# Where masked key copies get their zeros, when ScalarE loads its tables, and the slots of two kinds of transposes, in an eight-stage kernel on eight cores

## The chip, the cores and the metric

The kernel runs on the eight cores of one Trainium2 chip. Each core computes one of the eight sequences from start to end with the same program and its own copy of the parameters in its memory; the cores exchange nothing. The metric is the device time of the slowest core in microseconds (us). Each core has TensorE (PE: matrix products, with PEld for its weight loads), VectorE (DVE), ScalarE (ACT), GpSimd (POOL) and SyncE (SP, which here only issues DMAs and waits), and 16 DMA engines that serve the queues of SP and ScalarE.

## The reference

The input is x of 8 sequences x 512 positions x 128 features. Eight layers follow each other, and behind each x becomes the layer norm of x plus the layer's result:

```python
x = L0_attn_X                                   # (8, 512, 128)
x = _layernorm(x + attn0(x))    # 16 heads of 8, layer norm ahead, half-rope, biases, adds x once more
x = _layernorm(x + ffn0(x))     # 8 experts, top 2, hidden 352, silu(x w1) * (x w3) -> w2
x = _layernorm(x + attn1(x))    # 16 heads of 8, causal, alibi, temperature 2, biases
x = _layernorm(x + ffn1(x))     # silu(w1 x) * (w2 x), two layers of 512 with exact gelu, w3
x = _layernorm(x + attn2(x))    # one head of 128, rope, causal
x = _layernorm(x + ffn2(x))     # a shared expert of 128 and 8 of 64, top 2, silu gate
x = _layernorm(x + attn3(x))    # 16 heads of 8, rope, causal, output bias
x = _layernorm(x + ffn3(x))     # 8 experts of 512, top 2, gelu by tanh, biases
```

An attention with heads is, for each head,

```python
scores = jnp.einsum('bhqd,bhkd->bhqk', q, k) / jnp.sqrt(jnp.float32(DH))
attn = jax.nn.softmax(scores, axis=-1)
ctx = jnp.einsum('bhqk,bhkd->bhqd', attn, v)
```

## The kernel before

One program on each core goes through a first block and eight phases, each a block of its own: no engine starts the next block before all engines have ended the one before. In the profile the phases are told by the first letter of a buffer's name (a_ for an attention, m_ for a mixture of experts, f_ for the second FFN).

**The first block** (L2065 to L2101) clears constants and issues the first loads: SP's queue brings x, the identity, w_out, b_out and the head mask, ScalarE's queue gamma, b_qkv, w_qkv and the rope tables of the first attention. Meanwhile TensorE multiplies zeros by zeros (`keep_clock_up`, L70 to L73); such idle products stand at many places where TensorE would wait.

**attention_phase** (L76) is used for the first, second and last attention (a0, a1, a3); a0 alone normalises x first, into x_in. The 512 positions are four tiles of 128. The start is a chain: four transposes of x_in on TensorE (L241), a copy out with gamma on ScalarE (xT, L410 or L413), the projection to q, k and v (L351), and the bias, added by TensorE from two rows, a high part by ScalarE (b_hi, L407) and a low part by VectorE (b_part, b_parts, L540 and L542). In a0 the maker of x_in is VectorE (L532) behind GpSimd's 1/std (rstd, L480).

The 16 heads are four groups of four. In q_cat and k_cat a head has 32 columns, which hold high and low parts of its 8 numbers; VectorE and GpSimd (L487 to L495) fill them. A group's 128 columns are transposed on TensorE (L241, four transposes for keys, four for queries) and copied out to kT and qT. A product for one head needs the keys with all other heads' rows at zero: `k_maskT[g][:, j, :]`, 128 x 512 for each of the four heads j. For group 0 these come from multiplications by head_mask. For groups 1 to 3 GpSimd clears the whole buffers (L482, three memsets of 128 x 2048), and SP copies the head's 32 rows from kT by DMA (L227), twelve copies in a phase, each waiting for the zeros (`rows_cleared`) and for kT.

After that the work goes by slots. A slot holds one "max fill" (scores q.k into one of three banks, L278, whose row maxima VectorE takes, L612) and, LAG slots later, one "exp fill" (transposed scores with the maximum shifted in through q_shiftT, L278, exponentiated by ScalarE, L468), and behind these the products with v. LAG is 12 in a0 (64 slots) and 10 in the causal a1 and a3 (48 slots). Between the fills, at slots that tables give, stand: the transposes of key and query groups 1 to 3 (`TRANSPOSE_AT`); the second query transposes of each pair of heads, which carry the shift (bank TURN, copied out at L462), at slots 10, 18, 26, ... in a0 and 8, 14, 20, 26, 32, ... in a1 and a3; and the transposes of a finished group's output (`back_at`, from outT, L454, also into bank TURN), at slots 35, 51, 70 and 89 in a0 and 30, 42, 57 and 71 in a1 and a3.

```python
TRANSPOSE_AT = (4, 7, 9) if not causal else (4, 6, 7)
back_at = [out_at[g] + (4 if out_at[g] + 4 < TAIL else 7) for g in range(NG)]
```

**The other phases** are written in the same way, without slots: experts0_phase (first FFN, m0; ScalarE's copies c_rows at L956, Silu at L988, high parts of weights ahead of them at L939), ffn1_phase (Silu, two layers of Gelu at L1734 and behind), attention2_phase (transposed input copied at L1889), experts2_phase (Silu at L1238) and experts3_phase (Gelu by tanh at L1503). All of them are in-order streams, one for each engine, with semaphores between; no scheduler changes the order. The code names no table of ScalarE's functions; the loads seen in the trace are put in by the compiler ahead of the first activation that needs one.

## Time and profile before

| | |
|---|---|
| median of 3 runs | 530.23 us (526.73 to 530.55) |
| profiled execution | 530.08 us |
| its span (slowest core) | 528.4 us |
| spans of the eight cores | 522.7 to 528.4 us |
| TensorE busy | 459.8 us (87%) |
| VectorE, ScalarE, GpSimd busy | 60%, 52%, 35% |
| instructions | 8756 |

The span runs from the first to the last instruction of a core in the profiled execution; all times of rows below are counted from its start, on the slowest core. Busy shares are means over all stages. In a row, the text in square brackets is the engine's idle time just before the instruction and what ended it.

### The profile page before, as it was taken

How to read it: one execution, taken by the hardware profiler on the slowest of the kernel's cores; microseconds unless marked ns; L12 is line 12 of the kernel's file. 1: busy time of each engine (PE TensorE's matmuls, PEld its weight loads, DVE VectorE, ACT ScalarE, POOL GpSimd, SP SyncE). 2: the span in 40 equal slices, each digit the busy share in tenths (PEclk: the TensorE clock that was granted, in tenths of full speed). 3: DMA queues.
4: the chain of work that ended last, by engine and by line, in shares of the span. 5: the costliest groups of instructions: out<-in, count | busy, mean ns of one | idle time of the engine just before them, and what ended most of it. 6: DMA issues, size and time to landing. Idle time of an engine off the chain costs nothing. (4 is left out here: it accounts for less than half of the span.)

```text
span 528.4 us, 8756 instructions; the slowest of 8 cores (522.7 to 528.4 us)
## 1 busy us (share of the span) xinstructions
PE 459.8 (87%) x2284; PEld 290.3 (55%) x2284; DVE 316.1 (60%) x633; ACT 276.1 (52%) x508; POOL 183.8 (35%) x214
## 2 busy tenths in 40 slices
PE   5779999798999779998878989888799998789993
PEld 2555444364677547655457645554676554556662
DVE  4677773367999656664352145663665513696985
ACT  1167767276875227656276212651475551955761
POOL 6240000047798242023233010444422230253660
PEclk9789999977999988999999998788788888869997
DMA  3016900000000001700000020000055000000000
GB/s 90 0 44 188 306 33 0 1 1 2 1 1 0 2 0 44 232 6 1 1 2 1 1 76 0 1 1 0 11 180 191 1 2 1 1 0 2 0 2 20
DMA packets 7847, 19.10 MB, mean 36 GB/s; under 512 B 2516, under 2 KB 5088, under 8 KB 7160
## 3 DMA queue, kind: packets, MB, share of 16 engines
q1 hardware_dynamic: 7364, 17.82, 11.1%
q10 hardware_dynamic: 436, 0.73, 0.6%
q8 instruction: 21, 0.34, 0.3%
q14 instruction: 26, 0.21, 0.1%
HBM read 15.92 MB, written 0.26 MB: 31 GB/s over the span
## 5 line engine op out<-in xcount | busy, mean ns | idle before, releaser
L612 DVE TENSOR_REDUCE a_maxima<-a_banks 128x1 f32<-128x512 f32 (+1 forms) x160 | 96.9, 634 | 48.9 <-PE a_banks L302 33.9
L468 ACT ACTIVATE a_probs<-a_banks 128x512 f32<-128x512 f32 (+2 forms) x160 | 82.4, 569 | 39.4 <-PE a_banks L278 36.4
L278 PE MATMUL a_banks<-a_k_maskT,a_qT 128*128 128x512 f32 (+1 forms) x192 | 73.5, 413 | 3.0 <-DVE a_maxima L612 1.8
L278 PE MATMUL a_banks<-a_q_shiftT,a_k_maskT 128*128 128x512 f32 (+1 forms) x192 | 68.1, 398 | 3.0 <-ACT a_q_shiftT L462 2.4
L278 PEld LDWEIGHTS a_banks<-a_k_maskT,a_qT 128*128 128x128 f32 x192 | 39.3, 207 | 30.5 <-issue 29.3
L514 POOL TENSOR_SCALAR_AFFINE_SELECT a_probs<-a_probs 128x128 f32<-128x128 f32 (+1 forms) x84 | 27.4, 330 | 77.6 <-ACT a_probs L468 76.4
L1530 POOL TENSOR_TENSOR m_hid_lo<-m_gelu,m_hid_hi 128x512 fp32r<-128x512 f32 x23 | 32.7, 1438 | 37.2 <-DVE m_hid_hi L1582 21.9
L336 PE MATMUL a_banks<-a_probs,v_heads 128*32 128x512 f32 (+3 forms) x384 | 41.0, 518 | 1.0 <-POOL a_probs L514 1.0
L278 PEld LDWEIGHTS a_banks<-a_q_shiftT,a_k_maskT 128*128 128x128 f32 x192 | 36.2, 203 | 8.6 <-issue 7.1
L1007 POOL TENSOR_TENSOR m_up<-m_gate,m_up 128x512 f32<-128x512 f32 x21 | 29.8, 1425 | 7.4 <-ACT m_gate L988 7.4
L302 PE MATMUL a_banks<-mask_qk_sb,ident_b_sb 128*128 128x128 bf16 x128 | 30.4, 242 | 0.0
L1503 ACT ACTIVATE m_gelu<-m_hid_bank,m_b_sb 128x512 f32<-128x512 f32 x32 | 21.7, 684 | 14.1 <-PE m_hid_bank L700 10.4
L999 POOL TENSOR_TENSOR m_w_lo<-weights,m_w_hi 128x384 fp32r<-128x384 f32 x20 | 25.1, 1264 | 11.4 <-ACT m_w_hi L939 6.6
L517 POOL TENSOR_TENSOR a_rstd<-a_var_eps,neg_half 128x4 f32<-128x4 f32 x3 | 3.1, 1023 | 74.4 <-DVE a_var_eps L63 74.4
L698 PE MATMUL m_out_bank<-m_hid_hi,m_w_hi 128*128 128x512 f32 x51 | 22.2, 435 | 7.4 <-POOL m_hid_lo L1530 3.3
L73 PE MATMUL a_banks<-zeros 128*128 128x512 bf16 x100 | 27.3, 409 | 0.3 <-PEq L2065 0.3
L241 PE MATMUL a_banks<-ident_sb,q_cat 128*128 128x128 f32 x144 | 24.4, 297 | 3.1 <-DVE a_qk_tmp L602 3.1
L1040 DVE TENSOR_TENSOR m_hid_lo<-m_up,m_hid_hi 128x512 fp32r<-128x512 f32 x22 | 24.2, 1108 | 0.9 <-ACT m_hid_hi L962 0.9
L962 ACT ACTIVATE m_hid_hi<-m_up 128x512 fp32r<-128x512 f32 x22 | 13.9, 631 | 15.0 <-PE m_out_bank L700 12.4
L241 PEld LDWEIGHTS a_banks<-ident_sb,q_cat 128*128 128x128 f32 x144 | 18.0, 152 | 5.5 <-issue 5.1
L462 ACT ACTIVATE a_q_shiftT<-a_banks 128x512 fp32r<-128x512 f32 x24 | 14.4, 602 | 12.5 <-PE a_banks L241 12.1
L699 PE MATMUL m_out_bank<-m_hid_lo,m_w_hi 128*128 128x512 f32 x51 | 20.9, 409 | 0.0
(366 smaller groups left out, 1000.1 us busy)
## 6 DMA issues: line engine op xcount, KB each, us to landing
weights<-in_m_w SPq DMA_DIRECT2D x1, 4224.0 KB, 16.5
weights<-in_m_w SPq DMA_DIRECT2D x2, 2048.0 KB, 13.2
a_k_maskT<-a_kT SPq DMA_DIRECT2D x36, 64.0 KB, 2.0
weights<-in_f_h SPq DMA_DIRECT2D x2, 1024.0 KB, 9.4
weights<-in_m_w SPq DMA_DIRECT2D x1, 960.0 KB, 6.3
a_tables<-in_rope ACTq DMA_DIRECT2D x1, 512.0 KB
a_tables<-in_rope SPq DMA_DIRECT2D x1, 512.0 KB, 4.5
a_tables_sb<-in_a_tables SPq DMA_DIRECT2D x1, 512.0 KB
```

Source lines behind the costliest of these rows:

```text
L73: nc.tensor.matmul(bank, const["zeros"][:, 0:P], const["zeros"][:, :], start=True, stop=True)
L241: m = nc.tensor.transpose(by_tile(bank)[:, t, :], tiles[t], ident[:, :])
L278: return nc.tensor.matmul(out, lhs, rhs, start=True, stop=not mask_follows)
L302: m = nc.tensor.matmul(bank[:, at + t * P:at + k_len[t]], ident_b[:, :], mask_qk[:, :], start=False, stop=True)
L336: m = nc.tensor.matmul(banks[R * j:R * j + R, ACC, S - lens[kt]:S], v_heads[:, kt, g * HG + j, :], probs[:, n % RING, i * lens[kt]:(i + 1) ...
L468: nc.scalar.activation(probs[:, n % RING, 0:len(some) * lens[kt]], banks[:, st_bank[n], 0:len(some) * lens[kt]], ACT.Exp, scale=exp_scale) ...
L514: nc.gpsimd.affine_select(first, first, pattern=[[0, len(some)], [1, P]], compare_op=ALU.is_ge, fill=0.0, base=0, channel_multiplier=-1).t ...
L612: V.tensor_reduce(maxima[pair % 2][:, t, first:first + len(some)], banks[:, S1[n % 3], 0:len(some) * k_len[t]].rearrange("p (j k) -> p j k ...
L999: nc.gpsimd.tensor_tensor(w_parts[1][:, k % WRING, :], raw[:, k, :], w_parts[0][:, k % WRING, :], ALU.subtract).then_inc(w_lo_pool, 1)
L1007: nc.gpsimd.tensor_tensor(up[k % RING][:, :], gate[k % RING][:, :], up[k % RING][:, :], ALU.mult).then_inc(gated_done, 1)
L1040: V.tensor_tensor(hid[k % HRING][1][:, :], up[k % RING][:, :], hid[k % HRING][0][:, :], ALU.subtract).then_inc(hid_lo, 1)
L1530: nc.gpsimd.tensor_tensor(lo[:, :], gelu[i][:, :], hi[:, :], ALU.subtract).then_inc(lo_by_pool, 1)
```

## The change

Five things change.

- Zeros: GpSimd's three memsets of k_maskT go. SP, at the start of each attention_phase, issues three DMAs of 128 x 2048 zeros each from the constant `zeros` in SBUF, and then waits for all three where it waited for the memset.
- Tables: nine `preload_act_table` calls stand in ScalarE's stream, and with them the compiler puts in no load of its own. Exp is loaded in the first block behind ScalarE's DMA issues, at the end of m0, ffn1 and m2; Silu at the end of a1, in m0 ahead of the c_rows copies and in m2 behind the copy of `pick`; Gelu in ffn1 behind the first layer's high parts; Gelu by tanh in m3 behind the copy of `pick`.
- TRANSPOSE_AT goes from (4, 7, 9) to (7, 8, 10) in a0 and from (4, 6, 7) to (6, 7, 9) in a1 and a3.
- back_at goes two slots later for the groups that end before the tail: in a0 35, 51 to 37, 53, in a1 and a3 30, 42 to 32, 44.
- The first block has 7 idle products in place of 13.

```diff
@@ attention_phase
-        TRANSPOSE_AT = (4, 7, 9) if not causal else (4, 6, 7)
+        TRANSPOSE_AT = (7, 8, 10) if not causal else (6, 7, 9)
...
-        back_at = [out_at[g] + (4 if out_at[g] + 4 < TAIL else 7) for g in range(NG)]
+        back_at = [out_at[g] + (6 if out_at[g] + 6 < TAIL else 7) for g in range(NG)]
...
         def _(sp):
             semaphores.clear_last_phase(sp)
 
-            sp.wait_ge(rows_cleared, 1)
+            zeros = const["zeros"][:, :].bitcast(FP32).unsqueeze(1).to_broadcast([P, HG * S // (S // 2), S // 2])
+            for g in range(1, NG):
+                sp.dma_start(k_maskT[g][:, :, :].bitcast(FP32).rearrange("p j (i c) -> p (j i) c", i=2),
+                             zeros).then_inc(rows_cleared, 16)
+            sp.wait_ge(rows_cleared, 16 * (NG - 1))
             for g in range(1, NG):
                 sp.wait_ge(kT_ready, g)
...
             act.wait_ge(hT_psum, 1)
             nc.scalar.activation(headsT[:, :], banks[:, HT_BANK, :], ACT.Copy).then_inc(hT_ready, 1)
+            if next_table:
+                nc.scalar.preload_act_table(next_table)
...
         def _(pool):
...
-            for g in range(1, NG):
-                m = nc.gpsimd.memset(k_maskT[g][:, :, :].bitcast(FP32), 0.0)
-            m.then_inc(rows_cleared, 1)
-
             pool.wait_ge(rotated, 1)
@@ experts0_phase, ScalarE
             for k in range(EARLY + 4, WRING):
                 split_hi(k)
+            nc.scalar.preload_act_table(ACT.Silu)
             ahead = 0
...
+            nc.scalar.preload_act_table(ACT.Exp)
             hi_part(UNITS0 - 1)
@@ experts2_phase, ScalarE
                                  ACT.Copy).then_inc(pick_ready, 1)
+            nc.scalar.preload_act_table(ACT.Silu)
             for u in range(UNITS2):
...
             for u in range(1, UNITS2):
                 hi_part(u)
+            nc.scalar.preload_act_table(ACT.Exp)
@@ experts3_phase, ScalarE
                                  ACT.Copy).then_inc(pick_ready, 1)
+            nc.scalar.preload_act_table(ACT.Gelu_apprx_tanh)
@@ ffn1_phase, ScalarE
                 hi_part(o)
+            nc.scalar.preload_act_table(ACT.Gelu)
             for k in range(HT1):
                 split_h(1, k)
...
                                      scale=scale["h2"][:, o:o + 1]).then_inc(last_done, 1)
+            nc.scalar.preload_act_table(ACT.Exp)
@@ program
-                keep_clock_up(nc, idle_bank[:, :], const, 13)
+                keep_clock_up(nc, idle_bank[:, :], const, 7)
...
                 for dst, src, sem in param_loads("a0")[:4]:
                     act.dma_start(dst, src).then_inc(sem, 16)
+                nc.scalar.preload_act_table(ACT.Exp)
...
-        heads("a1", causal=True, alibi=True, pre_norm=False, residual=1.0, prefetch=in_weights(weights, I, FFN1)[0])
+        heads("a1", causal=True, alibi=True, pre_norm=False, residual=1.0, prefetch=in_weights(weights, I, FFN1)[0],
+              next_table=ACT.Silu)
```

On TensorE in the first attention, from the idle product ahead of slot 0 on, the max fills (L278, in the changed file L282) and the transposes of groups 1 to 3 (L241, there L245) stand as follows before:

```order
L73 MATMUL a_banks<-zeros 128x512
L278 MATMUL a_banks<-a_k_maskT,a_qT 128x512 x5
L241 MATMUL a_banks<-ident_sb,k_cat 128x128 x4
L241 MATMUL a_banks<-ident_sb,q_cat 128x128 x4
L278 MATMUL a_banks<-a_k_maskT,a_qT 128x512 x3
L241 MATMUL a_banks<-ident_sb,k_cat 128x128 x4
L241 MATMUL a_banks<-ident_sb,q_cat 128x128 x4
L278 MATMUL a_banks<-a_k_maskT,a_qT 128x512 x2
L241 MATMUL a_banks<-ident_sb,k_cat 128x128 x4
L241 MATMUL a_banks<-ident_sb,q_cat 128x128 x4
```

and so after:

```order
L73 MATMUL a_banks<-zeros 128x512
L282 MATMUL a_banks<-a_k_maskT,a_qT 128x512 x8
L245 MATMUL a_banks<-ident_sb,k_cat 128x128 x4
L245 MATMUL a_banks<-ident_sb,q_cat 128x128 x4
L282 MATMUL a_banks<-a_k_maskT,a_qT 128x512
L245 MATMUL a_banks<-ident_sb,k_cat 128x128 x4
L245 MATMUL a_banks<-ident_sb,q_cat 128x128 x4
L282 MATMUL a_banks<-a_k_maskT,a_qT 128x512 x2
L245 MATMUL a_banks<-ident_sb,k_cat 128x128 x4
L245 MATMUL a_banks<-ident_sb,q_cat 128x128 x8
```

Eight max fills instead of five come ahead of the second group's transposes, and the three groups then follow each other with one and two fills between.

On TensorE in the second attention, from the fourth group's key transposes (before) or the first query transposes that carry the shift (after) to the first exp fill, the row that reads a_q_shiftT (L302 and L306 add the alibi and causal mask to a fill). Before:

```order
L241 MATMUL a_banks<-ident_sb,k_cat 128x128 x4
L241 MATMUL a_banks<-ident_sb,q_cat 128x128 x4
L278 MATMUL a_banks<-a_k_maskT,a_qT 128x512
L302 MATMUL a_banks<-mask_qk_sb,ident_b_sb 128x128
L241 MATMUL a_banks<-ident_sb,q_cat 128x128 x4
L278 MATMUL a_banks<-a_k_maskT,a_qT 128x384
L302 MATMUL a_banks<-mask_qk_sb,ident_b_sb 128x128
L278 MATMUL a_banks<-a_k_maskT,a_qT 128x256
L302 MATMUL a_banks<-mask_qk_sb,ident_b_sb 128x128
L278 MATMUL a_banks<-a_k_maskT,a_qT 128x256
L302 MATMUL a_banks<-mask_qk_sb,ident_b_sb 128x128
L278 MATMUL a_banks<-a_q_shiftT,a_k_maskT 128x512
```

After:

```order
L245 MATMUL a_banks<-ident_sb,q_cat 128x128 x4
L282 MATMUL a_banks<-a_k_maskT,a_qT 128x384
L306 MATMUL a_banks<-mask_qk_sb,ident_b_sb 128x128
L245 MATMUL a_banks<-ident_sb,k_cat 128x128 x4
L245 MATMUL a_banks<-ident_sb,q_cat 128x128 x4
L282 MATMUL a_banks<-a_k_maskT,a_qT 128x256
L306 MATMUL a_banks<-mask_qk_sb,ident_b_sb 128x128
L282 MATMUL a_banks<-a_k_maskT,a_qT 128x256
L306 MATMUL a_banks<-mask_qk_sb,ident_b_sb 128x128
L282 MATMUL a_banks<-a_q_shiftT,a_k_maskT 128x512
```

The fourth group's transposes were ahead of the first query transposes that carry the shift and now stand behind them, two fills ahead of the first exp fill.

On SyncE's queue, from the loads of the first block to the first attention's row copies, the changed program has:

```order
L2086 DMA head_mask_sb<-in_head_mask 128x4
L2074 UNCONDITIONAL_BRANCH
L218 UNCONDITIONAL_BRANCH
L224 DMA a_k_maskT<-zeros 128x8x256 x3
L231 DMA a_k_maskT<-a_kT 32x512 x12
```

The row of L224 is new; it stands behind the first block's loads on the same queue and ahead of the twelve row copies, and on GpSimd the memsets of L482, which stood between rstd and the first low parts, are gone.

## Rows read from the trace of the kernel before

**Rows 1.** The page's busy time (share of the span) and number of instructions, by engine.

```profile
PE 459.8 (87%) x2284; PEld 290.3 (55%) x2284; DVE 316.1 (60%) x633; ACT 276.1 (52%) x508; POOL 183.8 (35%) x214
```

**Rows 2.** Timeline, first block, first attention: start, length, engine, line, operation [idle before].

```profile
1.88 5.60 PE L73 MATMUL idle_bank<-zeros 128*128 128x512 bf16 x13 [1.88 <-DVE zeros L2086]
...
5.01 0.20 POOL L2101 MEMSET v_heads<- 128x64 f32 x1
...
7.77 2.32 PE L73 MATMUL a_banks<-zeros 128*128 128x512 bf16 x10 [0.30 <-PEq L2065]
...
9.27 1.28 ACT L407 ACT_TABLE_LOAD   x1 [9.27 <-DMA a_b_out<-in_a_b_out]
...
10.47 5.29 POOL L482 MEMSET a_k_maskT<- 128x2048 f32 x3
...
10.63 5.78 DVE L532 TENSOR_SCALAR a_x_in<-x_sb,a_norm,a_rstd 128x128 f32<-128x128 f32 x4 [1.27 <-POOL a_rstd L480]
...
16.55 1.09 PE L241 MATMUL a_banks<-ident_sb,a_x_in 128*128 128x128 f32 x4 [6.47 <-DVE a_x_in L532]
16.95 0.41 DVE L540 TENSOR_SCALAR a_b_part<-a_b_part,ident_sb 2x384 f32<-2x384 f32 x1
...
17.74 0.78 ACT L410 ACTIVATE a_xT<-a_banks,a_gamma 128x512 f32<-128x512 f32 x1 [6.65 <-PE a_banks L241]
...
18.71 3.01 PE L351 MATMUL a_banks<-a_w_qkv,a_xT 128*128 128x256 f32 x8
```

**Rows 3.** Timeline, end of the first attention: its four normalisations.

```profile
102.29 1.12 DVE L636 TENSOR_SCALAR x_sb<-a_qk_rot,a_mean_var,a_rstd 128x128 f32<-128x128 f32 x4 [1.29 <-POOL a_rstd L517]
```

**Rows 4.** Timeline, start of the second attention.

```profile
186.72 5.29 POOL L482 MEMSET a_k_maskT<- 128x2048 f32 x3 [1.82 <-POOLq L794]
...
189.32 2.90 DVE L540 TENSOR_SCALAR a_b_part<-a_b_part,ident_sb 2x384 f32<-2x384 f32 x1
...
193.06 0.71 PE L354 MATMUL a_banks<-a_b_parts,ones_row 2*128 2x256 f32 x4 [1.87 <-DVE a_b_parts L542]
```

**Rows 5.** Table loads by line, first and last: busy us, ns of one | idle before.

```profile
L407 ACT ACT_TABLE_LOAD x2 | 2.6, 1283 | 17.1 <-DMA a_b_out<-in_a_b_out 9.3 <-PEq L794 7.8
...
L1503 ACT ACT_TABLE_LOAD x1 | 1.3, 1283 | 0.0
```

**Rows 6.** Timeline, TensorE's waits inside the first and the last attention.

```profile
31.46 1.08 PE L241 MATMUL a_banks<-ident_sb,k_cat 128*128 128x128 f32 x4 [1.50 <-POOL k_cat L495]
...
57.31 0.63 PE L241 MATMUL a_banks<-ident_sb,a_outT 128*128 128x128 f32 x4 [0.34 <-ACT a_q_shiftT L462]
...
379.24 1.06 PE L241 MATMUL a_banks<-ident_sb,k_cat 128*128 128x128 f32 x4 [0.98 <-POOL k_cat L495]
```

**Rows 7.** Windows: us; busy PE, PEld, DVE, ACT, POOL; granted clock; DMA share; GB/s.

```profile
5.50:9.30 3.80, 3.50 (x13) 1.19 (x12) 1.36 (x9) 0.03 (x1) 0.00 (x0) 1.00 0.53 170
```

**Rows 8.** Windows, same columns: weights from HBM; row copies inside SBUF.

```profile
56.00:60.00 4.00, 3.49 (x18) 2.29 (x16) 3.42 (x7) 3.59 (x8) 0.00 (x0) 1.00 1.11 338
209.00:211.00 2.00, 1.95 (x13) 1.39 (x13) 1.41 (x5) 1.17 (x2) 0.00 (x0) 1.00 0.41 107
```

**Rows 9.** The page's DMA issues: number, KB each, us to landing.

```profile
a_k_maskT<-a_kT SPq DMA_DIRECT2D x36, 64.0 KB, 2.0
```

**Rows 10.** Timeline, second attention: SyncE's row copies.

```profile
205.02 8.11 SPq L227 DMA_DIRECT2D a_k_maskT<-a_kT  x12
```

**Rows 11.** Windows, columns as in rows 7, behind the wait at 193.06.

```profile
195.00:204.00 9.00, 8.88 (x37) 6.41 (x37) 3.89 (x9) 4.71 (x10) 2.81 (x4) 0.62 0.00 0
```

**Rows 12.** Timeline, table loads in first FFN, second FFN, second-layer attention.

```profile
124.06 1.28 ACT L988 ACT_TABLE_LOAD   x1 [1.97 <-DVE m_up L1036]
...
284.57 1.28 ACT L1734 ACT_TABLE_LOAD   x1 [3.42 <-PE f_h_bank L700]
...
309.78 1.28 ACT L1889 ACT_TABLE_LOAD   x1 [9.80 <-PE a_pT_bank L1846]
311.07 0.60 ACT L1889 ACTIVATE a_xT<-a_pT_bank 128x512 f32<-128x512 f32 x1
```

More of the change, by code:

```diff
@@ L76, in attention_phase @@
 def attention_phase(nc, semaphores, name, x_sb, cats, params, const, causal, alibi, pre_norm, residual, prefetch,
-                    later_loads=()):
+                    later_loads=(), next_table=None):
     ctx = ExitStack()
```

## The prediction

> **What bounds the kernel now.** I read the page's busy shares first, then the gaps. TensorE is busy 87% of the span [rows 1], but it works in eight dependent stages, so what counts is not its busy time but the stretches in which everything waits for one instruction. At each stage's start the next layer's input must be normalised, transposed, copied by ScalarE and projected before TensorE has real work. So I read the timeline of the stage starts next, and it shows three such stretches. In the first attention TensorE waits 6.47 us for x_in, whose four normalisations take 5.78 us on VectorE beside GpSimd's three memsets of 5.29 us [rows 2]; four instructions of the same kind and size, SBUF to SBUF, take 1.12 us where GpSimd is idle [rows 3]. In the second attention one 2x384 multiply takes 2.90 us beside the same memsets [rows 4], against 0.41 us without them [rows 2], and TensorE waits 1.87 us for its product. And ScalarE loads a function table of 1.28 us twelve times (eleven rows, of which one holds two), mostly as the first thing of a stage [rows 5]. Inside the attentions TensorE's waits are short: 1.50 and 0.98 us for GpSimd's low parts of the keys, 0.34 us for a copy [rows 6].
>
> **The change part by part.** The sum is made against the profiled execution, 530.08 us; its span is 528.4, so 1.7 us lie outside, and the median of the runs, 530.23, is the same within 0.2.
>
> Start of the first attention. Block one ends with TensorE's 13 idle products, at 1.88 + 5.60 = 7.48; the next block's first instruction comes 0.30 later. With 7 at 5.60 / 13 = 0.43 each they end at 4.9, and then GpSimd's last memset is late, 5.21 [rows 2], so the block ends at about 5.5, 2.25 earlier. From block to x_in took 10.63 - 7.77 = 2.86, so x_in starts at 8.4 and, with the memsets gone, ends at 9.5. The ten idle products ahead of the transposes take 2.32 at 2.4 GHz [rows 2] and 4.3 at the 0.43 of 1.2 GHz, so they end between 7.9 and 9.8. The transposes then start at 9.7 instead of 16.55, and the projection, 2.16 behind them as before, at 11.9 instead of 18.71.
>
> Here a cover goes: all engines wait for the parameters too, which landed at 9.27 [rows 2] and were hidden behind x_in. The zero copies, 3 x 128 x 8 KB = 3.15 MB, now start at 5.6 on SP's queue, while 3.8 us x 170 GB/s = 0.65 MB of parameters are still to come [rows 7]. If both queues share evenly, the tail takes as long as 1.3 MB. The trace has no copy of zeros inside SBUF; the nearest rows are weights from HBM at 338 GB/s with the DMA engines full, and kT rows inside SBUF in 2 KB pieces, 107 GB/s at a share of 0.41, so 261 GB/s at full [rows 8]. The zeros go in pieces of 1 KB; I take no extra for that, since the parameters, in pieces of 0.5 KB and more, went at 170 GB/s with a share of 0.53, or 320 at full [rows 7]. That gives 3.9 to 5.0 us, so 9.5 to 10.6 for the parameters, then some 0.5 for the bias's high part (0.41 is VectorE's multiply of the same 2x384), 0.78 for xT and 0.19: a projection at 11.0 to 12.1. I take 12.0, a gain of 6.7, and 0.3 more because the 6.5 us without products, behind which I take a part of the projection's 3.01 us to have run at the lower level, are gone (0 to 1.3): **7.0**, bounds 5.5 and 8.0.
>
> The Trainium skill, "DMA: Bandwidth & Descriptors", "Queues, rings and completion order", says that each DMA engine takes turns between the queues it has work for, a packet at a time. By that rule the parameters on ScalarE's queue are slowed but not held up; the even share above stands without it, and no row here shows two queues at once.
>
> Zeros in time. The copies take 3.15 MB / 338 to 261 = 9.3 to 12.1 us and about 2.0 to land [rows 9], so they are there 11.7 to 14.5 us after a stage's start. The first row copies that wait for them need kT of the second group: 18.3 us after the start in the second attention before, 205.02 - 186.72 [rows 4, 10], some 14 after the change, 16 to 17 in the last, over 20 in the first. I count 0, and 0 to 1 us in the second for the range.
>
> Transposes of the second group later. In the first attention TensorE waited 1.50 us for GpSimd at slot 4 [rows 6]. Now three more score fills come first; they fill the wait, but the last of them needs a bank that VectorE frees only shortly before the wait ends, so the transposes start some 0.2 later than at 31.46 with 1.5 us of work done: **1.3** (0.6 to 1.5). In the causal attentions the order is 6, 7, 9 now: the fourth group stands one slot ahead of the first exp fill, and q_shift, which that fill needs, is behind kT and qT on ScalarE, 3 x 0.6 (the copy at 311.07 takes 0.60 [rows 12]). Only 0.9 us of TensorE's work covers 1.8, and at slot 8 the query transposes wait likewise for the third group's copy. I estimate 0.5 + 0.6 = 1.1 us of new waits in each, against 0.98 saved in the last attention [rows 6] and nothing in the second: -1.1 and -0.1.
>
> Output transposes two slots later. In the first attention they came one slot behind the query transposes and waited 0.34 for the copy out of the shared bank, twice [rows 6]: **0.7**. In the causal ones they now stand in the same slot as the query transposes and wait for that copy, where before the query transposes waited for VectorE: 0 (+-0.5 each).
>
> Second attention's start. Without the table load the bias's high part is 1.28 earlier, the multiply 2.49 shorter, so the bias is no longer late: it then waits for the projection, which starts 1.0 earlier and ends near 190.2. That is 193.06 - 190.2 = 2.9. TensorE's wait of 1.87 us was followed by 9 us at a mean granted clock of 0.62 [rows 11]; without it the transposes there should take 0.6 instead of 1.06. That is up to 2.5, of which VectorE and GpSimd, who feed the transposes, leave some 1.4. With the -1.1 above: **3.2**, bounds 1.8 and 5.4.
>
> Table loads. Three stood right between the transposed input and its copy, as at 309.78 [rows 12], where TensorE waits behind (second-layer attention, last attention, last FFN): 1.28 each. Three stood ahead of a weight's high part, which gives 0.9 each, since the transposes must land first (both first FFNs and the third). Gelu at 284.57 was on the path of a layer and moves into ScalarE's 3.4 us of idle time: 1.28. The third FFN's Silu moves into a shorter idle time; I count 0.5, between 0 and 1.28. Two are moved to no gain: the first FFN's Silu goes ahead of the c_rows copies that its own input needs (it stood behind them, at 124.06), where it costs the later copies about 0.4, and the last FFN's Gelu stays where it was, directly ahead of its use, where the row shows no idle time [rows 5, 12]. With -0.1 for the last attention's order: 3.8 + 2.7 + 1.3 + 0.5 - 0.4 - 0.1 = **7.8**, bounds 5 and 10. The load that was in the first attention was hidden. The preloads at stage ends stand behind ScalarE's last work, ahead of idle time such as the 9.80 us at 309.78.
>
> The Trainium skill, "ScalarE: Activation LUTs", "What ACT_TABLE_LOAD costs", gives about 2.66 us a switch, the load and a drain of 1.38. Rows say 1.28: the activation behind the load of 309.78 starts at 311.07 [rows 12]. By the page eight loads on the path would give 11 us more.
>
> Sum: 7.0 + 1.3 + 0.7 + 3.2 + 7.8 = 20.0, so 530.1 - 20.0 = **510**. With all lower bounds 5.5 + 0.6 + 0.4 + 1.8 + 5 = 13.3 less half a us for each causal output, 517.5; with all upper ones 8.0 + 1.5 + 0.7 + 5.4 + 10 = 25.6, 504.5.
>
> **The rivals.** (a) The zero copies are slow, and their wait takes the place of the memsets'. The rows inside SBUF were delivered at 107 GB/s, though issue may have limited them [rows 8]; at that rate 3.15 MB take 29.4 and with landing 32 us, and the row copies of the second group wait 32 - 21 in the first, 32 - 14 in the second and 32 - 17 in the last attention, less some 2 us of slack each: 38 us lost, 20 gained, **548**. It turns slower below about 130 GB/s (24 and 2 us: 3 + 10 + 7 lost), half of the 261, which is what a 1 KB piece would give if it took as long as one of 2 KB. For it: no row shows this copy; against it: the share of 0.41, and the parameters' 320. (b) The zeros run ahead of the parameters: 5.6 + 12.1 + 2.5 = 20.2 for them, a projection at 21.7, the first attention's start loses 3 instead of gaining 7.0: **520**. For it: the parameters are many packets of 512 B; against it: two queues. (c) The orders of the causal attentions cost twice what I took, and the later outputs half a us each time: **514**. (d) VectorE's slow instructions are not GpSimd's doing, and stay: 4.7 + 2.5 lost, **517**; against it both end within 0.7 us of the memsets' end, at 16.41 and 192.22. (e) The drain of the table loads does count: **499**; the row of 311.07 speaks against it.
>
> **How the numbers follow.** 510 has 0.59, (a) 0.06, (b) 0.12, (c) 0.12, (d) 0.06, (e) 0.05. The range of 502 to 520 takes in the bounds, (b), (c) and (d), and a part of (e) that is not worth more. Faster by over 1% means below 524.8, which is about what a measurement can tell here: all but (a) and a part of (b): 0.91; within 1%: 0.05; slower: 0.04.
>
> **What would show it.** In the profile after: x_in's four at about 1.1 us and TensorE's wait ahead of its transposes below 1 us; the projection at 11 to 12.5 us, with the wait for the parameters now ScalarE's last one; the multiply of the second attention at 0.4 us and no clock of 0.6 behind it; nine table loads, none between a transposed input and its copy; small new waits of TensorE for q_shift and qT at the start of the causal attentions. I am wrong if TensorE waits for row copies at the second group, if the parameters land after 13 us, or if the clock falls at other places so that the same instructions take longer.

## The result and the profile after

The changed kernel takes 512.95 us at the median of four runs (510.58 to 539.50) against 530.07 before, a ratio of 0.967 with an interval of 0.959 to 0.975: faster. Predicted were 510 us and a range of 502 to 520. The profiled execution took 510.58 us; its slowest core spans 509.0 us against 528.4. From the third attention on some cores run at a granted clock of 0.81, and ratios count only those runs (called undisturbed below) in which neither die lags far behind the other in this way, though single cores or all of them can be at 0.81 in these too.

The cores are no longer alike. All eight took 522.7 to 528.4 us before; now, by the view of the cores (span and mean granted clock of each):

```profile
core 0: 509.0 us, clock 0.916
core 1: 508.0 us, clock 0.912
core 2: 497.8 us, clock 0.962
core 3: 501.1 us, clock 0.969
core 4: 503.2 us, clock 0.959
core 5: 496.9 us, clock 0.969
core 6: 506.8 us, clock 0.915
core 7: 508.1 us, clock 0.912
```

Four cores are 6 to 12 us faster than the one that sets the time. That difference is not the change's: the 25 runs of the kernel before that were taken beside the experiments have such cores too. Over all runs, cores with a mean clock of 0.94 or more take 514.4 us at the median before (76 cores) and 499.4 after (16), and cores with one of 0.89 to 0.925 take 524.2 (124) and 509.1 (12). At like clock, that is within one of these two groups, the change is worth 15 us.

To see where, I compare by stages, where a stage lasts from the first transposes of its input on TensorE to those of the next (the attentions a0 to a3, the FFNs m0, f1, m2 and m3). All are us; "slowest" is core 7 before and core 0 after, "full clock" cores 2 to 5 after:

| stage | slowest before | slowest after | full clock after | slowest: gained |
|---|---|---|---|---|
| up to the transposes of a0 | 16.6 | 9.7 | 9.7 to 10.0 | 6.9 |
| a0 | 87.2 | 82.1 | 82.1 to 84.7 | 5.1 |
| m0 | 83.0 | 82.6 | 81.3 to 85.2 | 0.4 |
| a1 | 78.3 | 75.5 | 75.5 to 75.9 | 2.8 |
| f1 | 44.1 | 42.0 | 42.0 | 2.1 |
| a2 | 22.7 | 21.4 | 19.7 | 1.3 |
| m2 | 33.2 | 35.3 | 32.2 to 33.3 | -2.1 |
| a3 | 82.4 | 80.3 | 72.7 | 2.1 |
| m3 | 81.1 | 80.1 | 80.1 to 81.5 | 1.0 |

The gains add up to 19.6, the spans differ by 19.4. They are gains of the slowest cores: core 7 alone gains 20.3 us, core 0 alone 14.3, of which a1 is -0.8 (74.7 to 75.5) and a3 0.8 (81.1 to 80.3). The timeline of the start, on the slowest core after, answers to [rows 2]:

```profile
5.53 3.90 SPq L224 DMA_DIRECT2D a_k_maskT<-zeros  x3
...
8.40 1.12 DVE L534 TENSOR_SCALAR a_x_in<-x_sb,a_norm,a_rstd 128x128 f32<-128x128 f32 x4 [1.27 <-POOL a_rstd L486]
9.32 0.52 ACT L411 ACTIVATE a_b_hi<-a_b_qkv 2x384 fp32r<-2x384 f32 x1 [5.06 <-DMA a_b_out<-in_a_b_out]
...
9.67 0.63 PE L245 MATMUL a_banks<-ident_sb,a_x_in 128*128 128x128 f32 x4 [1.05 <-DVE a_x_in L534]
...
11.31 1.97 PE L355 MATMUL a_banks<-a_w_qkv,a_xT 128*128 128x256 f32 x8 [0.37 <-ACT a_xT L414]
...
23.29 0.63 PE L245 MATMUL a_banks<-ident_sb,k_cat 128*128 128x128 f32 x4
...
24.69 7.70 SPq L231 DMA_DIRECT2D a_k_maskT<-a_kT  x12
```

x_in takes 1.12 us in place of 5.78, TensorE waits 1.05 for it in place of 6.47, and the projection starts at 11.31 in place of 18.71. It takes 1.97 in place of 3.01. The parameters are there at 9.32, against 9.27 before. The zeros hardly ran beside them: issued from 5.53 on, their first packet moves at 7.26, when 0.22 of the 0.72 MB on ScalarE's queue were left, and the last of these ends at 8.68, against 8.58 before. The row at 23.29 has no wait in brackets: the 1.50 us for GpSimd [rows 6] are gone. The row copies start when kT is there, not when the zeros are.

The second attention on TensorE (timeline, slowest core after), to compare with [rows 4, 11]:

```profile
175.92 1.97 PE L355 MATMUL a_banks<-a_w_qkv,a_xT 128*128 128x256 f32 x8 [0.19 <-ACT a_xT L417]
177.81 0.73 PE L358 MATMUL a_banks<-a_b_parts,ones_row 2*128 2x256 f32 x4
...
181.56 1.06 PE L245 MATMUL a_banks<-ident_sb,k_cat 128*128 128x128 f32 x4
...
191.08 0.63 PE L245 MATMUL a_banks<-ident_sb,q_cat 128*128 128x128 f32 x4 [0.59 <-ACT a_qT L430]
...
194.33 0.47 PE L282 MATMUL a_banks<-a_q_shiftT,a_k_maskT 128*128 128x512 f32 x1 [1.05 <-ACT a_q_shiftT L466]
```

The wait of 1.87 us for the bias [rows 4] is gone, and the two new waits of the later transposes stand there, 0.59 for qT and 1.05 for q_shiftT. The key transposes still take 1.06, at the lower level of the clock, though a shorter stretch of it (3.4 us in place of 6.8).

That wait was not on all cores before. On cores 4 to 7 the 2x384 multiply took 2.90, on cores 0 to 3 it took 1.16 and TensorE did not wait for the bias. Core 0 before:

```profile
188.92 1.16 DVE L540 TENSOR_SCALAR a_b_part<-a_b_part,ident_sb 2x384 f32<-2x384 f32 x1
```

On cores 0 to 3 the stage took 74.7 to 75.5 us before and takes 75.5 to 75.7 now: there it gained nothing.

The third FFN got longer. Its router works on VectorE in instructions of 128x32 (m_key, m_tmp, m_best, m_coef) while GpSimd multiplies gates (m_gated). Before, on the slowest core:

```profile
339.38 1.28 ACT L1238 ACT_TABLE_LOAD   x1 [1.64 <-PE m_u_bank L700]
340.05 0.19 DVE L747 TENSOR_TENSOR m_best<-m_tmp,m_one 128x32 f32<-128x32 f32 x1
340.33 0.19 DVE L750 SCALAR_TENSOR_TENSOR m_key<-m_best,m_key 128x32 f32<-128x32 f32 x1
...
341.90 2.51 POOL L1256 TENSOR_TENSOR m_gated<-m_silu,m_gated 128x512 f32<-128x512 f32 x2 [3.01 <-ACT m_gated L1239]
...
341.92 1.31 DVE L753 TENSOR_TENSOR m_best<-m_best,m_second 128x32 f32<-128x32 f32 x1
...
343.65 0.80 DVE L756 TENSOR_TENSOR m_coef<-m_best,m_prob 128x32 f32<-128x32 f32 x1 [0.43 <-issue]
...
344.60 0.69 PE L1194 MATMUL m_misc<-ident_sb,m_coef 128*8 128x128 f32 x4 [0.87 <-DVE m_coef L756]
```

and after:

```profile
318.42 1.28 ACT L1239 ACT_TABLE_LOAD   x1
...
320.94 2.51 POOL L1262 TENSOR_TENSOR m_gated<-m_silu,m_gated 128x512 f32<-128x512 f32 x2 [1.37 <-ACT m_gated L1244]
321.01 1.26 DVE L752 SCALAR_TENSOR_TENSOR m_key<-m_best,m_key 128x32 f32<-128x32 f32 x1
...
322.35 0.19 DVE L739 TENSOR_REDUCE m_one<-m_key 128x4 f32<-128x32 f32 x1
322.61 0.89 DVE L741 TENSOR_TENSOR m_tmp<-m_key,m_one 128x32 f32<-128x32 f32 x1
323.57 0.19 DVE L743 TENSOR_TENSOR m_tmp<-m_tmp,rank_rows_sb 128x32 f32<-128x32 f32 x1
323.83 0.18 DVE L747 TENSOR_REDUCE m_one<-m_tmp 128x4 f32<-128x32 f32 x1
...
324.36 1.10 DVE L755 TENSOR_TENSOR m_best<-m_best,m_second 128x32 f32<-128x32 f32 x1
...
326.22 1.01 PE L1198 MATMUL m_misc<-ident_sb,m_coef 128*8 128x128 f32 x4 [3.44 <-DVE m_coef L758]
```

An instruction of this size with two inputs in SBUF takes 0.19 us alone and 0.8 to 1.3 beside a product of GpSimd; the reduction at 322.35, with one input, keeps its 0.19 there. With Silu loaded earlier GpSimd's products begin earlier in the router's chain and stretch three of its instructions instead of its last two. The coefficients come 13.0 us after the stage's first transposes, as before (12.9), but TensorE has finished all else sooner, waits 3.44 in place of 0.87, and runs behind that wait at the lower clock (four transposes in 1.01 us against 0.69). Core 0 is the worst here; cores 1, 6 and 7 take 34.6, which is 1.4 more than before at the same mean clock of 0.78.

### The profile page after: what moved, and what is told of

The parts are those of the page before. It is cut to its first block and busy times, and to the rows that moved or that the text cites. A ratio compares the mean times of both kernels' runs of the same rounds, so it can differ in the third digit from the quotient of the medians.

```text
span 509.0 us, 8727 instructions; the slowest of 8 cores (496.9 to 509.0 us)
## 1 busy us (share of the span) xinstructions
PE 449.2 (88%) x2264; PEld 283.0 (56%) x2278; DVE 311.2 (61%) x633; ACT 272.7 (54%) x505; POOL 167.2 (33%) x205
## 5 line engine op out<-in xcount | busy, mean ns | idle before, releaser
L282 PE MATMUL a_banks<-a_k_maskT,a_qT 128*128 128x512 f32 (+1 forms) x192 | 72.5, 404 | 2.8 <-ACT a_qT L430 1.2
L282 PE MATMUL a_banks<-a_q_shiftT,a_k_maskT 128*128 128x512 f32 (+1 forms) x192 | 68.3, 399 | 5.4 <-ACT a_q_shiftT L466 4.9
L282 PEld LDWEIGHTS a_banks<-a_k_maskT,a_qT 128*128 128x128 f32 x192 | 38.3, 201 | 30.0 <-issue 28.8
L1537 POOL TENSOR_TENSOR m_hid_lo<-m_gelu,m_hid_hi 128x512 fp32r<-128x512 f32 x23 | 33.1, 1453 | 35.3 <-DVE m_hid_hi L1589 21.9
L282 PEld LDWEIGHTS a_banks<-a_q_shiftT,a_k_maskT 128*128 128x128 f32 x192 | 36.1, 203 | 11.7 <-issue 10.1
L306 PE MATMUL a_banks<-mask_qk_sb,ident_b_sb 128*128 128x128 bf16 x128 | 30.0, 239 | 0.0
L1510 ACT ACTIVATE m_gelu<-m_hid_bank,m_b_sb 128x512 f32<-128x512 f32 x32 | 21.7, 684 | 13.8 <-PE m_hid_bank L702 10.6
L73 PE MATMUL a_banks<-zeros 128*128 128x512 bf16 x95 | 25.7, 408 | 0.7 <-PEq L2074 0.5
L245 PE MATMUL a_banks<-ident_sb,q_cat 128*128 128x128 f32 x144 | 23.4, 290 | 1.1 <-ACT a_qT L430 1.1
L602 DVE RECIPROCAL a_r_sum<-a_banks 128x16 f32<-128x16 f32 x12 | 3.0, 253 | 29.7 <-PE a_banks L245 29.7
L964 ACT ACTIVATE m_hid_hi<-m_up 128x512 fp32r<-128x512 f32 x22 | 13.9, 630 | 13.3 <-PE m_out_bank L702 11.7
L702 PE MATMUL m_out_bank<-m_hid_hi,m_w_lo 128*128 128x512 f32 x51 | 20.9, 410 | 0.0
## 6 DMA issues: line engine op xcount, KB each, us to landing
weights<-in_m_w SPq DMA_DIRECT2D x2, 2048.0 KB, 13.2
```

What stands on the lines that cost most here:

```text
L73: nc.tensor.matmul(bank, const["zeros"][:, 0:P], const["zeros"][:, :], start=True, stop=True)
L282: return nc.tensor.matmul(out, lhs, rhs, start=True, stop=not mask_follows)
L306: m = nc.tensor.matmul(bank[:, at + t * P:at + k_len[t]], ident_b[:, :], mask_qk[:, :], start=False, stop=True)
L702: return nc.tensor.matmul(out, wl[at_w], xh[at_x], start=False, stop=stop)
L1537: nc.gpsimd.tensor_tensor(lo[:, :], gelu[i][:, :], hi[:, :], ALU.subtract).then_inc(lo_by_pool, 1)
```

## The experiments

All are edits of the changed kernel. The stage times quoted are those of the table's kind.

**Zeros by GpSimd.**

```diff
-            for g in range(1, NG): sp.dma_start(k_maskT[g]..., zeros).then_inc(rows_cleared, 16)
+            for g in range(1, NG): m = nc.gpsimd.memset(k_maskT[g]..., 0.0)
```

> The changed kernel with the zeros written by GpSimd's three memsets again, all else as changed. My theory (a GpSimd write beside a VectorE instruction stretches the latter): x_in's four normalisations go from 1.12 back to about 5.8 us and the second attention's 2x384 multiply from 0.41 to about 2.9, so the first attention starts its projection some 4.7 us later and the second loses about 2.5; in all 520 us against 513, a ratio to the kernel before of 0.981. Rival (the slowness was the parameters' loads or the place in the program, not the memsets): both stay short and the time stays at 513, 0.967.

Measured: 515.6 us in the profiled run, the only undisturbed one, against 520 expected; the transposes of a0 at 14.0 to 14.7 us in place of 9.7 to 10.0, and a1 with 74.5 to 75.7 no longer. The start, timeline of its slowest core:

```profile
8.23 5.43 POOL L484 MEMSET a_k_maskT<- 128x2048 f32 x3
8.39 5.42 DVE L534 TENSOR_SCALAR a_x_in<-x_sb,a_norm,a_rstd 128x128 f32<-128x128 f32 x4 [1.27 <-POOL a_rstd L482]
13.96 1.09 PE L241 MATMUL a_banks<-ident_sb,a_x_in 128*128 128x128 f32 x4 [6.03 <-DVE a_x_in L534]
```

and its second attention:

```profile
180.13 5.66 POOL L484 MEMSET a_k_maskT<- 128x2048 f32 x3 [1.83 <-POOLq L796]
181.46 0.69 DVE L542 TENSOR_SCALAR a_b_part<-a_b_part,ident_sb 2x384 f32<-2x384 f32 x1
```

The first half of my theory holds: x_in is stretched to 5.42 us by the memsets, here 2.2 us earlier than before, which ends the rival that VectorE was slow for another reason. The second half fails. The 2x384 multiply is issued 1.33 us after the first memset of 1.8 us begins, gets through when that one ends, and takes 0.69; before, 1.28 us later behind a table load, it fell beside the second memset and, on the slowest core, lasted to the third one's end, 2.90. So in the second attention the table load had put the multiply in the memsets' way, and either half of the change would have cured it: without memsets, but with the load back (the next run), it takes 0.41.

**No table loads by hand.**

```diff
-            nc.scalar.preload_act_table(...)        # all nine
```

> The changed kernel without any table load by hand, so that the twelve automatic ones come back. My theory (a load costs its 1.28 us where TensorE waits behind it, and nothing where the router's chain on VectorE ends later anyway): the second FFN loses 2.1, the third attention 1.3, the last attention 1.3, the last FFN 1.0, the second attention about 1, the first and third FFN about 0; in all 6 to 7 us, 519.5, a ratio of 0.980. Rival one (a drain counts as well, 2.66 a load): 15 us or more, 528, 0.996. Rival two (the loads were hidden and the gain came from elsewhere): 513, 0.967.

Measured: a ratio of 0.980 (0.971 to 0.990), 516.9 to 521.4 us in undisturbed runs. The interval touches that of the change, but at like clock the cores are 7.4 and 7.7 us slower (medians 507.1 and 516.5 against 499.4 and 509.1). f1 takes 44.0 in place of 42.0, a2 21.0 to 22.7 against 19.7 and a3 73.9 against 72.7 on most full-clock cores, but m2 30.7 to 31.3 against 32.2 to 33.3: there the hand-placed load is a loss. That is my theory, with its sum of 6 to 7, save in the third FFN, where I had expected about 0. A drain for each load would have shown as twice as much in f1 and a3, and neither shows it. The Trainium skill, "ScalarE: Activation LUTs", "What ACT_TABLE_LOAD costs", has 2.66 us a switch with the drain; these stages don't agree. The 22.7 in a2 go with a stretch at TensorE's lower level that the 21.0 lack.

**Old slots.** Two kernels, one with the causal attentions' transposes at their old slots, one with all slots old.

```diff
-        TRANSPOSE_AT = (7, 8, 10) if not causal else (6, 7, 9)
+        TRANSPOSE_AT = (7, 8, 10) if not causal else (4, 6, 7)
```

> The changed kernel with the old slots 4, 6, 7 for the transposes in the two causal attentions. My theory: the new waits of TensorE for qT and q_shiftT (0.59 and 1.05 us in the second, 0.49 and 0.94 in the last attention) go, the wait for GpSimd's low part (0.98) comes back in the last one; 1.4 less in the second and 0.4 less in the last, 511 us, a ratio of 0.9635. Rival (the zeros are only just in time): the keys' copies are wanted 1 to 2 us earlier, wait for the zeros, and the waits come back at the first exp fills that read them: 513 or more, 0.967 or above.

> The changed kernel with all old slots, for the transposes of groups and of outputs, in all three attentions. My theory: the first attention loses its 1.3 for GpSimd's low part and the 1.9 measured behind the output transposes, the second gains 1.4 to 1.6, the last 0.4: 514.5 us, a ratio of 0.970. Rival (the orders matter through the clock more than through waits): the first attention's start falls to the lower clock as before and loses 3 more, 517.5, 0.976.

No run of the first kernel counts for a ratio (512.7 to 529.0 us). In its profile cores 2 and 3 are at 0.81 from m0 on, so I read the other six: a1 74.1 to 74.5 in place of 75.5, a3 71.7 and 73.3 at the full clock (72.7 with the new slots) and 79.6 to 81.0 at the lower one (80.3). The new slots cost the second attention 1.3 us, as their two waits said, and are about even in the last. The zeros were not late for the earlier row copies of this kernel. With all slots old a0 takes 84.3 to 86.0 in place of 82.1 to 84.7, some 2 us. The one undisturbed run took 517.1 us, which is the rival's figure and not my 514.5; but the projection is not slower (1.97 us), so its mechanism, a lower clock at the start, is not what is seen, and the rest of that run's time stays open.

**Idle products.**

```diff
-                keep_clock_up(nc, idle_bank[:, :], const, 7)
+                keep_clock_up(nc, idle_bank[:, :], const, 13)
```

> The changed kernel with 13 idle products in the first block again. My theory: the block ends at 7.5 in place of 5.3 us, the first transposes start at 11.9 in place of 9.7, 2.2 us later, and the rest of the first attention is as long as before: 515. Rival one (the parameters, which land at 9.3, set the start in any case): 1 us or less. Rival two (the six products kept the clock up for the projection): the first attention's rest gets shorter by the 1.4 us of a fallen clock, and the loss is below 1.

Measured: 0.979 (0.974 to 0.983), 515.9 us; the transposes of a0 start at 10.6 to 12.0 in place of 9.7 to 10.0. My 2.2 holds on three cores (11.9 to 12.0); on the other five it is 0.9 to 1.4, nearer to rival one. The parameters are not why: the 13 products take 5.71 us on core 1, which starts at 11.97, and 4.28 on core 0, which starts at 10.56, so a part of them ran at the higher level there.

**Smaller pieces of zeros.**

```diff
-            zeros = ...to_broadcast([P, HG * S // (S // 2), S // 2])
+            zeros = ...to_broadcast([P, HG * S // (S // 8), S // 8])
```

> The changed kernel with the zeros copied in pieces of 256 B in place of 1 KB, the same bytes. Theory one (bytes set the time, 9.4 us for the three copies): nothing changes, 513. Theory two (each piece costs the same, so four times the time, 37 us and landing): the row copies of the second group wait for the zeros, some 18 us in the first attention, 25 in the second and 23 in the last, about 575; this is the rival of the prediction in which the zeros' wait takes the place of the memsets'. Between the two, the second attention is the first to lose, from about 11.5 us of copying on, since its row copies start 13.4 us after its start.

Both missed: the packets of one phase's zeros are spread over 15 us in place of 10, 50% more. The waits of TensorE, by what it waited for (us in total, times, longest), on the slowest core:

```profile
PE a_banks L282 <- DMA a_k_maskT<-a_kT: 5.4, 2, 3.4
```

a1 takes 76.7 in place of 75.5 on most cores and a3 78.4 to 79.3 in place of 72.7: a wait of up to 3.4 us for keys and, from within it, TensorE's lower level for 6.8 us. The ratio is 0.9785 (0.972 to 0.985). This is rival (a) in small, and it hit the last attention harder than the second, which I had named first. In the change itself, on core 0, the last zeros have landed at 187.65 and 362.26 and the first kT ends at 189.32 and 362.94, with the row copies 0.08 behind it: the margin is 1.7 and 0.7 us. Over the eight cores it is 1.2 to 2.1 in the second attention and 0.3 to 1.1 in the last, but for core 4, where the zeros land 0.9 us late, at 365.20:

```profile
363.73 0.60 ACT L451 ACTIVATE a_kT<-a_banks 128x512 fp32r<-128x512 f32 x1 [1.23 <-PE a_banks L245]
...
365.32 1.22 SPq L231 DMA_DIRECT2D a_k_maskT<-a_kT  x2
```

No core's TensorE waits for row copies, so this cost nothing yet, but there is no room left.

**GpSimd's products behind the coefficients, and Silu later.** Two ways to take the collision out of the third FFN.

```diff
+            pool.wait_ge(coef_ready, 1)
             for u in range(BY_POOL):
                 pool.wait_ge(banks_read, u + 1)
```

> The changed kernel, but in the third FFN GpSimd waits for the router's coefficients before its gate products (one wait more, the same work). My theory (VectorE's 0.19 us instructions of the router last 0.9 to 1.3 us when they stand beside one of GpSimd's products, and the Silu loaded earlier has moved the products there): three stretched ones go back to 0.19, the coefficients come some 2.5 us earlier, TensorE's wait of 3.4 us falls to about 1 and the fall of the clock behind it goes; the third FFN takes 32.5 in place of 34.6 us on cores at the lower mean clock and 30.5 in place of 32.2 on the others: 511 us. Rival (the products are themselves due, so that delaying them holds up the second half of the stage as much as the coefficients held the first): the third FFN stays within 0.5 us of what it was.

```diff
                 act.wait_ge(hid_psum, u + 1)
+                if u == 0:
+                    act.wait_ge(hid_psum, 2)
+                    nc.scalar.preload_act_table(ACT.Silu)
```

The load behind the copy of `pick` goes.

> The changed kernel with the third FFN's Silu loaded later: ScalarE first waits for two hidden units, then loads, some 2 us after the place that the change gave it. My theory (the earlier load was a loss there, since it brought GpSimd's products into the router's chain on VectorE): two of the three stretched VectorE instructions go back to 0.19 us and the third FFN takes about 31 us in place of 32.2 on cores at the full clock, 33 in place of 34.6 on the others, although ScalarE works later. Rival (an earlier Silu is a gain or nothing, and the longer stage comes from the clock alone): 32.2 and 34.6 or more.

Measured: with the products held back m2 takes 28.7 us on all eight cores in place of 32.2 to 33.3 at the full clock; with Silu later 29.1 to 30.7, with one router instruction still stretched on the slowest core (0.78). Both gain more than I expected. The one undisturbed run of each, 502.3 and 501.7 us, has no core at 0.81, so these times say little beside 510.6; at like clock the cores of the first are 2.7 to 2.9 us faster than the change's. The timeline of the first, slowest core:

```profile
325.73 0.19 DVE L752 SCALAR_TENSOR_TENSOR m_key<-m_best,m_key 128x32 f32<-128x32 f32 x1
...
326.26 0.19 DVE L741 TENSOR_TENSOR m_tmp<-m_key,m_one 128x32 f32<-128x32 f32 x1
...
327.94 0.19 DVE L758 TENSOR_TENSOR m_coef<-m_best,m_prob 128x32 f32<-128x32 f32 x1 [0.43 <-issue]
...
328.27 0.60 PE L1198 MATMUL m_misc<-ident_sb,m_coef 128*8 128x128 f32 x4 [1.01 <-DVE m_coef L758]
328.33 2.54 POOL L1263 TENSOR_TENSOR m_gated<-m_silu,m_gated 128x512 f32<-128x512 f32 x2 [4.05 <-DVE m_coef L758]
```

The three stretched router instructions are back at 0.19, TensorE's wait is 1.01 and its transposes take 0.60, at the upper level. So the change's early Silu cost this stage 1.5 to 3 us, and the collision, not ScalarE's table, held it up.

**Versions that put this together.** Three, all with the old slots in a1 alone and the products held back in m2. The first also loads m0's Silu behind the first picks (not shown); the third has six idle products on TensorE ahead of m0's wait for its coefficients, the middle line here.

```diff
+        TRANSPOSE_AT = (7, 8, 10) if not causal else (4, 6, 7) if alibi else (6, 7, 9)
...
+            keep_clock_up(nc, out_bank[:, :], const, 6)
...
+            pool.wait_ge(coef_ready, 1)
```

> The changed kernel with three edits that the runs so far point to: the old transpose slots in the second attention alone (1.3 us by the run with old causal slots), GpSimd's gate products in the third FFN behind the coefficients (about 2 us), and the first FFN's Silu loaded behind the first picks, in ScalarE's idle time ahead of the first projections, in place of ahead of c_rows (about 1 us). My theory: they add up, 508.5 us, a ratio of 0.959. Rival (what is won ahead of a wait on the router is lost at it): no more than 1.3 us, 511.5.

> The changed kernel with the old transpose slots in the second attention alone and GpSimd's gate products behind the coefficients in the third FFN, and the first FFN as in the change. My theory: 1.3 and 3.5 us less than the change; the first FFN goes back from 83.5 to 87 us, as it was with the third edit, to 81.3 to 86.8; 508.5 us, a ratio of 0.959. Rival (the third edit was without effect, the first FFN's spread is chance): the same 509.5 as with it.

> As the kernel with two edits, and six idle products more on TensorE in the first FFN ahead of its wait for the router's coefficients, 1.4 us at 2.4 GHz. My theory: where that wait was 2.9 us, TensorE's clock no longer falls behind it (6.8 us at the lower level, worth up to 3.4), where it was 0.5 the products cost 0.9; the first FFN takes 82 to 83 us on all cores in place of 81.3 to 86.8, and the slowest core gains 1 to 3 us: 507. Rival (the falls of the clock in this stage come behind c_rows and not behind this wait): the stage gets 0.9 longer on most cores, 509.5 to 510.

Measured: the first 510.07 us in its undisturbed run, the second 0.949 (0.939 to 0.959), the third 0.942 (0.938 to 0.945), 497.9 to 498.6 us in its three undisturbed runs. The third is clear of the change's interval (0.959 to 0.975), the second touches it. Part of both ratios is that fewer of their cores were at 0.81: at like clock the cores of the second and third take 495.1 and 494.2 us at the median against 499.4, and at the lower mean clock 506.1 both against 509.1, so the edits are worth 3 to 5 us, near the 4.8 that I added up. a1 takes 73.1 to 74.4 and m2 28.6 to 30.9 in all three. m0 spans 83.3 to 87.1 in the first, so that edit is no gain, 81.3 to 86.7 in the second and 83.6 to 85.0 in the third: the idle products narrow it, but no core is below 83.6 where five had 81.3, so not the 82 to 83 that I expected. That the third reads lower than the second has to do with its undisturbed runs having no core at 0.81, so the products' own worth stays open.

## Why the prediction was right, and which steps missed

The median came out 3 us above the forecast and the profiled run 0.6, and that closeness is luck: in the profile the start and the first attention gained 12.0 us where 9.0 were predicted, the table loads 4.8 where 7.8 were, and the two errors cancel. The second attention's term, too, held only on the cores that set the time, and at like clock the whole gain is 15 us, not 20. (The sum of the lower bounds comes to 517.8, not 517.5, with half a us off for each of two outputs; the range isn't touched by it.)

- **Start of the first attention**, predicted 7.0 with an upper bound of 8.0: the projection came 7.4 earlier and itself took 1.0 less (1.97 for 3.01), where I had counted 0.3, so 8.4. Parted by experiment: 4.0 to 5.0 for the memsets, up to 2.2 for the idle products. The zeros' packets started at 7.26, not at 5.6, and the parameters were not delayed by them, so the cover that I saw go cost nothing; ScalarE's wait for them ended at 9.32, ahead of x_in's end at 9.52.
- **Rest of the first attention**, predicted 2.0 (1.3 and 0.7): 3.6, which is the 6.9 and 5.1 of the table less the 8.4. The terms of the two orders were sized by the waits named [rows 6] alone. All old slots gave back some 2 us of it, as predicted. The rest goes with the clock: before, on the slowest core, TensorE ran at the lower level for 6.8 us around the projection and for 3.4 behind the wait of 1.50, where the transposes took 1.08 for 0.63; after, for none on core 0 and for 3.4 on core 7. At a like mean clock of 0.96 a0 takes 86.8 to 87.2 before and 84.7 after, the predicted 2 us. No single edit taken back brought the whole loss again, so what keeps the clock up is not shown.
- **Zeros in time**, 0 (0 to 1): 9.9 to 10.4 us for 3.15 MB or 303 to 318 GB/s, close to the weights' rate [rows 8]. On core 0 they land 13.2 and 13.8 us after the start of the second and the last attention, within my 11.7 to 14.5, but the row copies of the last came 14.5 after it, not 16 to 17. So they have there 0.3 to 1.1 us to spare on seven cores and are 0.9 late on one; TensorE waits for them on none.
- **Second attention**, predicted 3.2: 2.8 on the slowest core. The new waits are 0.59 and 1.05 against 0.5 and 0.6. The cause of the first part was wrong in one point: the stretched multiply was short again by the table load's going alone. And I had read one core: on cores 0 to 3 the multiply took 1.16, nothing waited for it, and the stage gained nothing.
- **Table loads**, predicted 7.8: m0, f1, a2, m2, a3 and m3 gained 0.4 + 2.1 + 1.3 - 2.1 + 2.1 + 1.0 = 4.8. f1 (2.2 predicted), a2 (1.28), m3 (1.28) came as predicted, and a3 got 0.9 more than its 1.28 - 0.1, but that is core 7, which before ran 3.4 us of the stage at the lower level; cores 0, 1 and 6 got 0.8. The step that failed is the third FFN, "0.9" and "0.5": I priced ScalarE's time on the path and did not ask what an earlier Silu would set off on GpSimd. The row of VectorE that shows it (1.31 beside m_gated) was in the trace before.
- **Rivals**: (a) came only with smaller pieces; (b) did not come, as the zeros' packets started late, and with only the last 1.4 us of the parameters beside them the sharing of two queues was hardly tried (the trace before, too, has both queues moving until 8.6, a row that I had said was missing); (c) was half right for the waits in the second attention (1.64, between my 1.1 and its 2.2) and wrong for the outputs, 0.65 against 0.88 before; (d) fell by the zeros run, (e) by the automatic tables.

What stays open is the clock of 0.81. In the profile before, all eight cores had it from the third attention to the last FFN; after, only cores 0, 1, 6 and 7, and these set the time. The last attention in the windows view (stretch; us; busy PE, PEld, DVE, ACT, POOL; granted clock; DMA share; GB/s), first core 0, then core 5:

```profile
350.00:420.00 70.00, 62.95 (x423) 41.87 (x424) 35.43 (x72) 38.37 (x77) 21.34 (x54) 0.81 0.36 118
```

```profile
350.00:405.00 55.00, 49.49 (x386) 32.33 (x388) 31.35 (x63) 35.58 (x73) 20.65 (x52) 1.00 0.35 123
```

It is worth 7.6 us in a3 (80.3 against 72.7), 1.7 in a2 and 2 to 3 in m2. None of my terms contains it. It takes no edit to keep a core out of it: in the 25 other runs of the kernel before, 76 of 200 cores have a mean clock of 0.948 to 0.965 and span 511.4 to 518.4 us, the others 522.0 to 532.4.

## What to carry to other kernels

When two engines stretch each other's instructions, an engine that gets faster moves the collision: list what the earlier result releases, on which engine it runs, and what small instructions of a dependent chain stand there. An independent product can be held back behind the chain for one semaphore wait, and that was worth more (3.5 us) than the table load that caused it. Put bulk clearing on DMA queues early, and know by how much it is early, on every core and by the landing: here 0.3 to 1.1 us, and once 0.9 late. A wait read on one core need not stand on the others.

## What the runs showed of the hardware

- A GpSimd instruction beside a VectorE instruction of certain kinds does not slow it by a share; the VectorE instruction ends about when one of GpSimd's does: 0.69 us where 0.5 of a memset were left, 1.26 for a 0.19 us instruction beside m_gated. The multiply issued in the middle of the second of three memsets got through behind that one on four cores (1.16) and behind the third on the other four (2.90). A reduction with one input beside m_gated, at 322.35, stays at 0.19. The Trainium skill, "SBUF — State Buffer", "SBUF: two separate sides", describes a port pair of the two engines that is locked for a whole instruction, by a VectorE operation in a two-port mode, or by one with two inputs in SBUF against a GpSimd operation that reads SBUF. The rows beside m_gated agree; the trace doesn't name the mode of the instructions beside the memsets.
- Copies of zeros inside SBUF ran at 303 to 318 GB/s in pieces of 1 KB and 200 to 214 in pieces of 256 B (3.15 MB in 9.9 to 10.4 and 14.7 to 15.7 us).
- The clock of 0.81 came to pairs of neighbouring cores: 0, 1, 6 and 7 here, 2 and 3 alone in the first of the combined versions, two of a die while the other two kept 1.00. The Trainium skill, "TensorE: Matmul & The Clock Gate", "Seeing it yourself", has a peak-current limit that takes a whole die to 13/16. The level agrees; the reach differs in these runs, and they decide here.
